# Feed-forward weights prepared inside the attention loop instead of ahead of the feed-forward stage

**Trace summary.** One profiled execution on the slowest core, in us unless ns is written; L12 is line 12 of the kernel. 1 busy time (PEld: TensorE's weight loads), 2 busy tenths in 40 slices (PEclk: granted clock), 3 DMA queues, 4 the chain that ended last, 5 costly groups with the idle time before them and its releaser, 6 DMA issues.

```text
span 2465.0 us, 53922 instructions
## 1 busy us (share of the span) xinstructions
PE 2307.6 (94%) x20515; PEld 1580.3 (64%) x20515; DVE 1273.2 (52%) x3165; ACT 1166.1 (47%) x1702; POOL 166.8 (7%) x282
## 2 busy tenths in 40 slices
PE   2889999999998965999999999999999999999998
PEld 1545555555554753777777777777777777777776
DVE  6343533443342545555555555555555555555554
ACT  0354645555554534454454454454454454444443
POOL 4000000000000240000000000000000000000000
PEclk9999999999999986999999999999999999999999
DMA  5799989898773022000000000000000000000000
GB/s 29 95 145 126 131 128 131 131 131 126 113 126 53 1 53 62 3 2 2 2 1 1 2 1 1 2 1 1 2 1 1 2 1 1 2 1 1 2 1 3
DMA packets 67613, 99.97 MB, mean 41 GB/s; under 512 B 45873, under 2 KB 53586, under 8 KB 67487
## 3 DMA queue, kind: packets, MB, share of 16 engines
q1 hardware_dynamic: 56664, 97.87, 26.8%
q10 hardware_dynamic: 10825, 0.31, 0.7%
HBM read 18.58 MB, written 2.41 MB: 9 GB/s over the span
## 4 chain that ended last, share of the span: by engine, by line
PE 52%; ACT 7%; issue 2%; DVE 1%; SPq 0%; DMA 0%; ACTq 0%; POOL 0%; POOLq 0%; DVEq 0%
PE psf L1494 13%; PE psf L1484 11%; PE psf L1527 10%; PE psf L1508 8%; PE psf L1519 3%; PE psf L1500 3%; ACT L1583 2%; ACT L1578 2%; ACT C L1575 1%; PE psf L1524 1%; PE psf L1533 1%; ACT HF L1583 1%; PE psf L1536 1%; DVE ZT L1679 1%; SPq L1394 0%
## 5 line engine op out<-in xcount | busy, mean ns | idle before, releaser
L1583 ACT ACTIVATE HF<-psf 128x768 f32<-128x768 f32 x512 | 387.1, 808 | 258.1 <-PE psf L1484 257.7
L1494 PE MATMUL psf<-HF,CT 128*64 128x384 f32 x2048 | 386.8, 499 | 0.3 <-DVE YT L1649 0.3
L1484 PE MATMUL psf<-R,FD 64*128 64x384 f32 x3072 | 339.1, 352 | 7.9 <-ACT HF L1583 7.9
L1527 PEld LDWEIGHTS psf<-FW,YT 128*128 128x128 f32 (+1 forms) x1280 | 211.9, 189 | 135.1 <-issue 133.0
L1527 PE MATMUL psf<-FW,YT 128*128 128x384 f32 (+1 forms) x1280 | 293.1, 358 | 1.8 <-DVE LT L1665 1.8
L1508 PE MATMUL psf<-FW,ZT 128*128 128x192 f32 x1536 | 291.9, 325 | 0.7 <-DVE ZT L1679 0.7
L572 DVE SCALAR_TENSOR_TENSOR GQ<-ps,TQB,GQ 128x512 f32<-128x512 f32 x147 | 101.6, 746 | 368.0 <-PE ps L678 368.0
L1484 PEld LDWEIGHTS psf<-R,FD 64*128 64x128 f32 x3072 | 256.5, 185 | 53.1 <-issue 37.2
L1569 ACT ACTIVATE R<-psf 128x384 fp32r<-128x384 f32 x256 | 125.9, 492 | 295.8 <-PE psf L1527 295.8
L1676 DVE COPY ZS<-psf 128x384 f32<-128x384 f32 x256 | 142.6, 557 | 237.9 <-PE psf L1494 236.3
L1640 DVE TENSOR_TENSOR R<-psf,R 128x384 fp32r<-128x384 f32 x256 | 142.8, 558 | 234.0 <-ACT R L1569 234.0
(11 more groups left out here) (249 smaller groups left out, 2700.8 us busy)
## 6 DMA issues: line engine op xcount, KB each, us to landing
GQ<-G SPq DMA_DIRECT2D x196, 192.0 KB, 5.2
DQ<-D SPq DMA_DIRECT2D x100, 192.0 KB, 7.2
DQ<-Y SPq DMA_DIRECT2D x96, 192.0 KB, 7.4
X<-in_x SPq DMA_DIRECT2D x42, 224.0 KB, 8.1
out_tokens<-fo SPq DMA_DIRECT2D x64, 36.8 KB
FW<-in_fw SPq DMA_DIRECT2D x1, 2304.0 KB, 15.3
X<-in_x SPq DMA_DIRECT2D x72, 14.0 KB, 8.6
C<-in_fw SPq DMA_DIRECT2D x2, 384.0 KB
```

Source lines behind the costliest of these rows:

```text
L1484: ins = mm(ps[:, HB + 2 * c + img, 0:HH], D[IMG[img], e % 2, pd, P * c:P * c + P], R[IMG[img], e % 2, pr, cols], start=(n == 0), stop=(n = ...
L1494: ins = mm(ps[IMG[img], ZB, 0:HH], CT[:, i // 2 % 2, c, IMG[img]], HF[:, 2 * (i % 2) + c, img, :], start=(c == 0), stop=(c == 1))
L1527: ins = mm(b[:, 0:HH], YT[0:rows, s, py, :], W1[0:rows, pw, HH * i:HH * i + HH], start=(n == 0), stop=(n == 4))
L1583: act.activation(HF[:, 2 * (i % 2) + c, :, :], ps[:, HB + 2 * c:HB + 2 * c + 2, 0:HH], ACT.Gelu_apprx_tanh).then_inc(h_act, 1)
```

**Timings so far.**

| what | value |
|---|---|
| time, median of 3 | 2465.11 us |
| profiled execution, its span | 2466.74 us, 2465.0 us |
| busy share of PE, DVE, ACT, POOL | 94%, 52%, 47%, 7% |
| granted clock from 870 to 890 us | 1.00 |
| granted clock from 910 to 950 us | 0.50 |
| last instruction of attention ends | 910.29 us |
| DMA share from 910 to 920, 920 to 930 and 930 to 940 us | 0.86, 1.05, 0.79 |
| rounding FB into FW1 on ACT, 33x3072 | 2.76 us |
| turning `phi` on PE: 16 transposes at 0.50 clock | 3.67 us |
| rounding `phi` on ACT, 3 activations | 2.83 us |
| the rest of `phi` on DVE, 4 subtractions of 0.69 us | 2.76 us |
| filling constant rows of YT on DVE (64x128, then 1x128) | 0.36 and 0.97 us |
| copies of the first pair to YP on POOL | 0.77 and 0.96 us |

**Reference program.**

```python
def ffn(x, phi, w1, b1, w2, b2):             # phi (4,256,192), w1 (4,192,768), w2 (4,768,192)
    logits = einsum('bnd,esd->bnes', x, phi)
    dispatch = softmax(logits, axis=1)        # over the tokens of an image
    combine = softmax(logits.reshape(B, N, E * S), axis=-1).reshape(B, N, E, S)
    slots = einsum('bnd,bnes->besd', x, dispatch)
    h = gelu(einsum('besd,edh->besh', slots, w1) + b1)
    y = einsum('besh,ehd->besd', h, w2) + b2
    return einsum('besd,bnes->bnd', y, combine)
```

**Change tried.** The weights get tiles of their own, allocated from the other end of the on-chip memory before attention starts, with a separate tile for raw `w1`. The loads are issued at the start of attention. ScalarE and VectorE split `w1` and `b1` at the ends of attention steps 1 to 7. TensorE turns `phi` after the last scores, in step 8, and its split follows on ScalarE and VectorE; the statistics of the last two groups move behind the loop on VectorE, one on either side of the `phi` part. In the feed-forward phase only the fills of DT and YT and some constants remain. The removed lines of that phase stand in the listing above in full.

```diff
+class FeedForwardWeights:
...
+    def __init__(self, nc, ctx):
+        def sb(name, shape, dt=F32):
+            return ctx.enter_context(nc.sbuf_tensor(name, shape, dt, side="right"))
...
+        self.PT = sb("PT", [P, 4, NS], F32R)
+        self.W1 = sb("FW1", [P, 4, EXPERTS * HID], F32R)
+        self.W2 = sb("FW2", [P, EXPERTS * HID // P, E])
+        self.B2 = sb("FB2", [P, EXPERTS, E])
+        self.PH = sb("PH", [P, SCH, 2 * P])
+        self.FB = sb("FB", [P, EXPERTS * HID])
+        self.RAW = sb("RAW", [P, EXPERTS, HID])
+        self.phi_in = sem("f_phi_in")
...
+def attention_phase(nc, a, XT, Y1, ident, fw):
...
+            for e in range(EXPERTS):
+                sp.dma_start(fw.RAW[:, e, :], a["fw1"][e, 0:P, :]).then_inc(fw.upper_in, 16)
+            sp.wait_ge(fw.bias_zero, 1)
+            for row in (SLOT, EH):
+                sp.dma_start(fw.FB[row:row + 1, :], a["fb1"].rearrange("(u e) n -> u (e n)", u=1)).then_inc(fw.bias_in, 16)
+            for lo, to in ((0, 0), (P, P), (P, P + SLOT)):
+                n = P if to == 0 else SLOT
+                sp.dma_start(fw.PH[:, :, to:to + n], a["phi"].rearrange("e (k p) d -> p (e k) d", p=P)[:, :, lo:lo + n]).then_inc(fw.phi_in, 16)
+            sp.dma_start(fw.W2[:, :, :], a["fw2"].rearrange("e (k p) d -> p (e k) d", p=P)).then_inc(fw.last_in, 16)
+            sp.dma_start(fw.B2[:, :, :], a["fb2"].rearrange("(u e) n -> u e n", u=1).broadcast_to([P, EXPERTS, E])).then_inc(fw.last_in, 16)
+            for e in range(EXPERTS):
+                sp.wait_ge(fw.upper_lo, e + 1)
+                for rows in (LOW, HIGH):
+                    sp.dma_start(fw.RAW[rows, e, :], a["fw1"][e, P:E, :]).then_inc(fw.lower_in, 16)
+            sp.wait_ge(fw.lower_in, 32 * EXPERTS)
+            sp.wait_ge(fw.last_in, 16 * 2)
...
+            pool.memset(fw.FB[:, :], 0.0).then_inc(fw.bias_zero, 1)
...
+            def phi_turned():
+                pe.wait_ge(fw.phi_in, 16 * 3)
+                pe.wait_ge(u_cp, STEPS)
+                pe.wait_ge(vp_cp, STEPS)
+                for k in range(2):
+                    for c in range(SCH):
+                        ins = nc.tensor.transpose(ps[:, 2 * k + c // 4, P * (c % 4):P * (c % 4) + P], fw.PH[:, c, P * k:P * k + P], ident[:, :])
+                ins.then_inc(fw.phi_mm, 1)
...
+                if s == STEPS:
+                    phi_turned()
...
+            def upper_rounded(experts):
+                act.wait_ge(fw.upper_in, 16 * EXPERTS)
+                for e in experts:
+                    act.activation(fw.W1[:, 0, fw.columns(e)], fw.RAW[:, e, :], ACT.Copy).then_inc(fw.upper_hi, 1)
+
+            def lower_rounded(experts):
+                act.wait_ge(fw.lower_in, 32 * EXPERTS)
+                for e in experts:
+                    act.activation(fw.W1[:, 2, fw.columns(e)], fw.RAW[:, e, :], ACT.Copy)
+                    act.activation(fw.W1[LOW, 3, fw.columns(e)], fw.RAW[LOW, e, :], ACT.Copy).then_inc(fw.lower_hi, 1)
+
+            def bias_rounded(half):
+                act.wait_ge(fw.bias_in, 16 * 2)
+                n = slice(2 * HID * half, 2 * HID * half + 2 * HID)
+                act.activation(fw.W1[SLOT:KE, 3, n], fw.FB[SLOT:KE, n], ACT.Copy).then_inc(fw.bias_hi, 1)
+
+            def phi_rounded():
+                act.wait_ge(fw.phi_mm, 1)
+                for k, rows, at in ((0, P, 0), (2, P, 2), (3, SLOT, 2)):
+                    ins = act.activation(fw.PT[0:rows, k, :].rearrange("p (c n) -> p c n", c=2), ps[0:rows, at:at + 2, :], ACT.Copy)
+                ins.then_inc(fw.phi_hi, 1)
...
+                if s in (1, 2):
+                    upper_rounded((2 * s - 2, 2 * s - 1))
+                if s in (3, 6):
+                    bias_rounded(s // 3 - 1)
+                if s in (4, 5):
+                    lower_rounded((2 * s - 8, 2 * s - 7))
+                if s == STEPS:
+                    phi_rounded()
...
+            def upper_rest(experts):
+                for e in experts:
+                    dve.wait_ge(fw.upper_hi, e + 1)
+                    dve.tensor_tensor(fw.W1[:, 1, n], fw.RAW[:, e, :], fw.W1[:, 0, n].bitcast(F32), ALU.subtract).then_inc(fw.upper_lo, 1)
...
+            def phi_rest():
+                dve.tensor_copy(fw.PT[HIGH, 3, :], nil[HIGH, 0:1].broadcast_to([SLOT, NS])).then_inc(fw.phi_lo, 1)
+                dve.wait_ge(fw.phi_hi, 1)
+                for c in range(2):
+                    n = slice(512 * c, 512 * c + 512)
+                    dve.tensor_tensor(fw.PT[:, 1, n], ps[:, c, :], fw.PT[:, 0, n].bitcast(F32), ALU.subtract)
+                    ins = dve.tensor_tensor(fw.PT[HIGH, 2, n], ps[HIGH, 2 + c, :], fw.PT[HIGH, 2, n].bitcast(F32), ALU.subtract)
+                ins.then_inc(fw.phi_lo, 1)
...
-                if s >= 2:
+                if 2 <= s < STEPS:
                     statistics(s - 2)
+                if s in (2, 3):
+                    upper_rest((2 * s - 4, 2 * s - 3))
+                if s in (4, 7):
+                    bias_rest(s // 3 - 1)
+                if s in (5, 6):
+                    lower_rest((2 * s - 10, 2 * s - 9))
+            statistics(STEPS - 2)
+            phi_rest()
+            statistics(STEPS - 1)
...
-        PREPARED = 10
+        PREPARED = 6
...
-            def param(dst, src, loaded=par):
-                sp.dma_start(dst, src).then_inc(loaded, 16)
-
-            for lo, to in ((0, 0), (P, P), (P, P + SLOT)):
-                n = P if to == 0 else SLOT
-                param(PH[:, :, to:to + n], a["phi"].rearrange("e (k p) d -> p (e k) d", p=P)[:, :, lo:lo + n], par_phi)
-            for e in range(EXPERTS):
...
-            pool.memset(FB[:, :], 0.0)
...
-            pool.wait_ge(prep, 2)
             pool.memset(DT[:, :, :, KT:SLOT], 0.0).then_inc(zero, 1)
...
-            pe.wait_ge(par_phi, 16 * 3)
-            for k in range(2):
-                for c in range(SCH):
-                    ins = nc.tensor.transpose(ps[:, 2 * k + c // 4, P * (c % 4):P * (c % 4) + P], PH[:, c, P * k:P * k + P], ident[:, :])
-            ins.then_inc(tr, 1)
             pe.wait_ge(prep, PREPARED)
             pe.wait_ge(zero, 2)
...
-            act.wait_ge(tr, 1)
-            psA, psB = (ps[:, 2 * k:2 * k + 2, :] for k in range(2))
...
-            act.wait_ge(par, 16 * NPAR)
-            for k, rows, h in ((0, P, 0), (2, P, 1), (3, SLOT, 1)):
-                for e in range(EXPERTS):
-                    ins = act.activation(W1[0:rows, k, HID * e:HID * e + HID], stage(h, e)[0:rows], ACT.Copy)
...
-            act.activation(W1[SLOT:KE, 3, :], FB[SLOT:KE, :], ACT.Copy).then_inc(p_hi, 1)
...
-            dve.wait_ge(p_hi, 1)
-            for c in range(2):
...
             for slot in range(2):
                 dve.tensor_copy(YT[HIGH, slot, 3, :], ones[HIGH, 1:2].broadcast_to([SLOT, P])).then_inc(prep, 1)
-            dve.wait_ge(prep, 6)
+            dve.wait_ge(prep, 2)
```

More of the change, by code:

```diff
@@ L767, in load_attention_weights, with sem, columns @@
     dma(WPJ[:, :, :], a["wproj"].rearrange("(h k) n -> k h n", h=2)).then_inc(done, 16)
-def attention_phase(nc, a, XT, Y1, ident):
+EXPERTS, HID = 4, 768
+SLOTS = 256
+NS = EXPERTS * SLOTS
+SCH = NS // P
+LOW, HIGH = slice(0, SLOT), slice(SLOT, P)
+KE = EH + 1
+class FeedForwardWeights:
+    def __init__(self, nc, ctx):
+        def sb(name, shape, dt=F32):
+            return ctx.enter_context(nc.sbuf_tensor(name, shape, dt, side="right"))
+        def sem(name):
+            return ctx.enter_context(nc.semaphore(name))
+        self.PT = sb("PT", [P, 4, NS], F32R)
[6 more added lines that the diff above has]
+        self.phi_in = sem("f_phi_in")
+        self.upper_in = sem("f_upper_in")
+        self.lower_in = sem("f_lower_in")
+        self.bias_zero = sem("f_bias_zero")
+        self.bias_in = sem("f_bias_in")
+        self.last_in = sem("f_last_in")
+        self.upper_hi = sem("f_upper_hi")
+        self.upper_lo = sem("f_upper_lo")
+        self.lower_hi = sem("f_lower_hi")
+        self.lower_lo = sem("f_lower_lo")
+        self.bias_hi = sem("f_bias_hi")
+        self.bias_lo = sem("f_bias_lo")
+        self.phi_mm = sem("f_phi_mm")
+        self.phi_hi = sem("f_phi_hi")
+        self.phi_lo = sem("f_phi_lo")
+    def columns(self, e):
+        return slice(HID * e, HID * e + HID)
+def attention_phase(nc, a, XT, Y1, ident, fw):
     PAIRS = HALF
@@ L810, in attention_phase @@
         eps = sb("eps", [P, GP, 2])
+        nil = sb("nil", [P, 1])
         ps = ctx.enter_context(nc.psum_tensor("psa", [P, 8, 512], F32))
@@ L874, in _ @@
             pool.memset(RI[0:EH, 0:EH], 0.0)
+            pool.memset(nil[:, :], 0.0)
             pool.memset(eps[:, :, 0:1], 1e-5)
@@ L1138, in statistics, with lower_rest, bias_rest @@
                 dve.wait_ge(stat, g + 1)
+            def upper_rest(experts):
+                for e in experts:
+                    dve.wait_ge(fw.upper_hi, e + 1)
+                    n = fw.columns(e)
```

(58 more changed lines are left out.)

**After the run.** Change in run time: -1.2%.

The kernel with the change takes 2434.73 us, median of 5 runs (2431.23 to 2440.75), against 2465.11 us (2460.11 to 2468.91). The ratio is 0.9883, 95% interval 0.986 to 0.9905: faster by 30.4 us, in the predicted range of 2427 to 2440. The profiled execution, with a span of 2439.0 us, is the longest of the five; its span is 26.0 us under that of before.

The account below looks back on a forecast made before the run. TensorE bounds attention and the feed-forward pipeline, and its 37.0 us wait for weights between them lies on the path. 37.0 - 3.5 - 1.5 = 32 us saved gives 2433 us, 8 times in 10 between 2427 and 2440.

Parts of the forecast that it names:

- what stays in the gap: Between attention and feed-forward: phase entry, two constants, the fills of YT and the copies to YP remain, about 3.5 us.
- The tail: End of attention: TensorE's 16 transposes push back the last transposes and outputs by about 1 us; `phi` work mostly runs beside outputs.
- the main term: Gap between attention and feed-forward, 37.0 us, all on the path: some 33.5 us go as weight preparation moves into attention.
- The work is free in the loop: Attention loop: added ScalarE and VectorE work nearly all fits into their waits of 2.9 and 2.7 us a step; 0.5 us allowed.
- hold up the start of attention: Start of attention: if transfers hold it up, some of the saving comes back; no size given.
- The clock in the first pair: First pair of feed-forward: if the granted clock comes back sooner, 3 to 5 us more go.
- The other side: Attention loop: additions stall TensorE, about 27 us exposed, clock 0.50 for half the loop, 50 us more; near 2509 us; slower 0.02.

**Why the prediction was right, and where it missed.**

**The cause of the gain.** Before, TensorE waited between the end of attention and the first transpose of tokens for the feed-forward weights to arrive, be rounded and be subtracted: 37.0 us in the trace. With the change that gap is 2.2 us. That is 34.8 us less, where 33.5 were forecast: the prediction added up 3.5 us for what stays in the gap, but the copies of the first pair on GpSimd took 0.34 and 0.24 us and ran beside VectorE's fills. The tail of attention gives 5.9 us back and the rest of the kernel 1.5. In the two traces 27.5 us are saved, counted from the first query matmul; the medians differ by 30.4 us (ratio 0.9883, 0.986 to 0.9905).

**How much of the fit is luck.** The forecast was 32 us saved. The gap gave 1.3 us more than forecast and the loop 0.6 more, the tail 4.9 less and the stretch behind it 1.5 less, which makes the 27.5 us of the traces. That the median, 2434.73 us, lies 1.7 us from the forecast of 2433 is partly luck: errors of both signs, and a spread between executions, 2431.23 to 2440.75 us, of which the trace shows the slowest. The cause and the main term were right.

**Transfers and splits both counted.** With the transfers started in attention but all the splits left behind it, the gap was 23.5 us and the kernel took 2451.31 us; with only `phi` left behind it, 11.8 us and 2444.98 us. So about 13.5 us were the transfers, 11.7 the splits of `w1` and `b1`, and 9.6 `phi`.

**The work is free in the loop, as forecast.** The prediction argued that the roundings and subtractions fit into waits that ScalarE and VectorE already had, since TensorE is busy the whole time there, and allowed 0.5 us. From the first query matmul to the last it is 86.3 us before and 86.2 after. ScalarE's waits for the queries fell from 23.0 to 11.1 us. Doing the roundings of `w1` twice still left the stretch at 86.3 us, so there was room for even more. The transfers, 0.78 and 1.07 of the DMA engines' share from 790 to 810 us, ran beside this loop and did not stretch it either. Nor did they hold up the start of attention, which the prediction left open: from TensorE's first transpose of attention to the first query matmul it is 4.93 us in both kernels.

**The tail was mis-sized.** The prediction put 1 us on the tail, for TensorE's 16 transposes of `phi`. From the last query matmul to the end of attention the trace has 29.9 us before and 35.8 after: 5.9 us. Most of it was not `phi`. What cost 4.9 us was the second half of the `b1` subtraction, 1.75 us on VectorE at the end of step 7. The prediction averaged the waits over all 8 steps; but after step 7 there are no queries and no new values on TensorE to cover VectorE, and VectorE runs in order, so its copy of the last gates came late and TensorE waited 2.90 us where it had waited 1.12. (The Trainium skill, "PSUM — Partial Sum Buffer", section "Engine vs sequencer instructions", says that the queues of ScalarE, VectorE and GpSimd are strict FIFO; the trace agrees, the copy starting at 895.35 us, right after the subtraction that began at 893.56 ended.) After that wait the granted clock fell from 1.00 to 0.50 (896 to 902 us), and output matmuls of 0.49 us took 0.85. (The Trainium skill, "TensorE: Matmul & The Clock Gate", section "What's actually happening": "the default state is throttled, and activity releases the throttle"; the trace agrees, with TensorE waiting before the fall, and with matmuls of 0.49 us again at the end of attention after it had worked on.) From the gate products to the end of these outputs it is 7.4 us after and 4.4 before; with the 1.8 us of longer wait that makes 4.8. With that subtraction moved to step 4 the tail was 30.9 us, 1.0 over before. That is the size forecast for `phi`, but only about half of it is outputs pushed back by TensorE's transposes; the other half lies behind the last outputs, where VectorE's subtractions of `phi` stand ahead of the last statistics. With `phi` turned and split behind attention, and the `b1` subtraction still in step 7, the tail was 35.9 us, no shorter than the 35.8 of the change: the clock fell a second time there, to 0.50 from 906 to 908 us, and the last outputs took 1.7 us longer than in the change. The medians of the kernel with the `b1` subtraction moved, 2432.74 us, and of the change, 2434.73 us, do not separate; that the 4.9 us are gone stands on the traces, one execution of each.

**The clock in the first pair.** The prediction left open 3 to 5 us more, had the granted clock come back sooner. It did not: the clock is 0.50 from 930 to 940 us, and from the first transpose to VectorE's first copy of the tile ZS, late in the first pair, it is 24.9 us after and 24.8 before.

**The other side.** The prediction's way to a slower kernel, about 27 us exposed in the loop and the clock at 0.50 in half of it, did not come about in the loop; a small piece of the same mechanism did in the tail.

**What stays open.** From the first transpose of tokens to the end the change takes 1519.2 us and before 1517.7, and all five kernels with the weights in their own tiles lie between 1519.1 and 1520.0. No run tells why.

**What to carry to other kernels.**

Preparation of weights that stands between two phases can give back nearly its whole length (34.8 of 37.0 us here) if the phase before is bound by one engine and the others wait in it; put the work where an engine's wait for the busy one ends, and read that wait step by step, not as a mean. Keep such additions out of the last steps of a pipelined loop, where the busy engine has nothing left to cover a late partner. Work taken out of such a tail need not come back as time: read the granted clock of the stretch before and after. When doubling the added work leaves the loop's length unchanged, the room was there.

**What the runs showed of the hardware that was not expected.**

A 2.9 us wait of TensorE, next to an otherwise busy stretch, was followed by half clock for several microseconds: matmuls of 97x192 at 0.85 us instead of 0.49, which together with the wait itself made the tail 4.9 us longer than in the kernel without that wait. All three profiled kernels with the 2.9 us wait show it. After a wait of 1.12 us at the same place, in the kernel before, the one with this split moved and the one with all splits behind attention, the clock stayed at 1.00.

With the transposes of `phi` taken out of the tail, and that wait of 2.9 us still in it, the clock fell again soon after it had come back: TensorE waited 0.99 and 0.78 us with four transposes between, and matmuls of 97x192 took 0.85 us. With the 1.91 us of transposes in place the clock stayed at 1.00. It also stayed at 1.00 in the kernel with all splits behind attention, which has no `phi` in the tail and waits of 0.99 and 0.79 us at this place, but no earlier fall. So the same two waits were followed by a fall only where one had come before; no run tells why.
